# Two states per instruction in the scan stage of a state-space layer

## What was changed

Drive, scan and product by C now take two states (512 columns) in one instruction, so there are 256 steps; ScalarE still issues one exponential per state and TensorE two matmuls per pair. The rings of dA and of the drives have two pairs, and the rings of state and product two pairs, the same four states as before. The two rings of pairs for the drive fill the two PSUM banks, and dx goes to SBUF; y_sum goes from SBUF to the unused half of bankY, and x_dbl has one buffer in place of two.

```diff
-            xdbl = sb("x_dbl", [R + 2 * N, 2, QT])
+            xdbl = sb("x_dbl", [R + 2 * N, QT])
             xpad = sb("x_padded", [P, 2, QB, S + 3])
             acc = sb("conv_sum", [P, 2, QT])
             prod = sb("tap_product", [P, 2, QT])
             th = sb("tanh", [P, 2, QT])
-            gsum = sb("y_sum", [P, QT])
             spc = sb("log_rest", [P, QT])
-            NA = 3
-            dA = sb("dA", [P, NA, QT])
-            hs = sb("state", [P, 4, QT])
-            hc = sb("state_C", [P, 4, QT])
+            NA = 2
+            NH = 2
+            M = N // 2
+            dA = sb("dA", [P, NA, 2, QT])
+            hs = sb("state", [P, NH, 2, QT])
+            hc = sb("state_C", [P, NH, 2, QT])
+            dx = sb("dx", [P, QT])
             bc_d = nc.dram_tensor("bc_scratch", (NQ, 2 * N, QT), F32).ap()
             bank_x, bank_d = (ps("bank_" + n, [P, D]) for n in ("x", "dt"))
             bank_z = [ps(f"bank_z{i}", [P, D]) for i in range(2)]
             bankY = [ps(f"bankY{i}", [P, D]) for i in range(2)]
 
 
-            NX = 3
-            bank_dx = [ps(f"bank_dx{i}", [P, 2, QT]) for i in range(2)]
-            dx, bx = bank_dx[0][:, 0, :], [bank_dx[(i + 1) // 2][:, (i + 1) % 2, :] for i in range(NX)]
+            NX = 2
+            bx = [ps(f"bank_bx{i}", [P, 2, QT]) for i in range(NX)]
+            gsum = [bankY[i][:, QT:] for i in range(2)]
...
-                            if q > 0:
-                                step(q - 1, j, n)
+                            if q > 0 and n % 2 == 1:
+                                step(q - 1, j, n // 2)
...
-                    def step(q, j, n):
-                        i = (q * JD + j) * N + n
-                        if j == 0 and n == 0:
+                    def step(q, j, m):
+                        i = (q * JD + j) * M + m
+                        if j == 0 and m == 0:
                             for c4 in range(N // 4):
                                 pl.wait_ge(bc_in[c4], 16 * q + 16)
                         pl.wait_ge(sc, NA + i + 1)
                         pl.wait_ge(y_mm, i + 1)
-                        pl.tensor_tensor(hc[:, n % 4, :], hs[:, n % 4, :], BC[:, q % 2, 1, n, :],
+                        pl.tensor_tensor(hc[:, i % NH, :, :], hs[:, i % NH, :, :], BC[:, q % 2, 1, 2 * m:2 * m + 2, :],
                                          ALU.mult).then_inc(hc_ok, 1)
...
-                        pe.wait_ge(hc_ok, 4 + J * N + n + 1)
-                        pe.matmul(bankY[j % 2][:, 0:QT], ident[:, :], hc[:, n % 4, :],
-                                  start=(n == 0), stop=(n == N - 1)).then_inc(y_mm, 1)
-                        if q > 0 and N * j + n in OUT:
-                            t, jo = OUT[N * j + n]
-                            out_part(q - 1, t, (jo,))
-                        if q == NQ - 1 and j > 0 and n == N - 4:
+                        pe.wait_ge(hc_ok, NH + i + 1)
+                        for h in range(2):
+                            mm = pe.matmul(bankY[j % 2][:, 0:QT], ident[:, :], hc[:, i % NH, h, :],
+                                           start=(m == h == 0), stop=(m == M - 1 and h == 1))
+                        mm.then_inc(y_mm, 1)
+                        for n in (2 * m, 2 * m + 1):
+                            if q > 0 and N * j + n in OUT:
+                                t, jo = OUT[N * j + n]
+                                out_part(q - 1, t, (jo,))
...
                             act.wait_ge(bc_mm, q + 1)
+                            if q > 0:
+                                act.wait_ge(bc_out, 16 * q)
                             for r in (slice(0, R), slice(R, R + 2 * N)):
-                                act.activation(xdbl[r, q % 2, :], bank_x[r, 0:QT], ACT.Copy).then_inc(bc_cp, 1)
+                                act.activation(xdbl[r, :], bank_x[r, 0:QT], ACT.Copy).then_inc(bc_cp, 1)
...
                         act.wait_ge(sc, i + 1)
-
-                        act.activation(batches(dA[:, i % NA, :])[:, :, 1:S], batches(delta[:, q % 2, j, :])[:, :, 1:S],
-                                       ACT.Exp, scale=chan[:, j, n:n + 1]).then_inc(da_ok, 1)
+                        for h in range(2):
+                            n = 2 * m + h
+                            act.activation(batches(dA[:, i % NA, h, :])[:, :, 1:S],
+                                           batches(delta[:, q % 2, j, :])[:, :, 1:S],
+                                           ACT.Exp, scale=chan[:, j, n:n + 1]).then_inc(da_ok, 1)
 
...
-                            dve.wait_ge(chain, last["bx"][N - 1])
+                            dve.wait_ge(chain, last["bx"][M - 1])
                         if j == 0:
                             dve.wait_ge(dl_ok, 2 * q + 2)
                             for c4 in range(N // 4):
                                 dve.wait_ge(bc_in[c4], 16 * q + 16)
-                        last["dx"] = c.count(dve.tensor_tensor(dx, delta[:, q % 2, j, :],
+                        last["dx"] = c.count(dve.tensor_tensor(dx[:, :], delta[:, q % 2, j, :],
                                                                xc[:, q % 2, j, :], ALU.mult))
 
-                    def drive(q, j, n):
-                        i = (JD * q + j) * N + n
-                        if n == 0:
+                    def drive(q, j, m):
+                        i = (JD * q + j) * M + m
+                        if m == 0:
                             dve.wait_ge(chain, last["dx"])
                         if i >= NX:
                             dve.wait_ge(sc, NA + i - NX + 1)
-                        last["bx"][n] = c.count(dve.tensor_tensor(bx[i % NX], dx,
-                                                                  BC[:, q % 2, 0, n, :], ALU.mult))
+                        last["bx"][m] = c.count(dve.tensor_tensor(
+                            bx[i % NX][:, :, :], dx[:, :].unsqueeze(1).to_broadcast([P, 2, QT]),
+                            BC[:, q % 2, 0, 2 * m:2 * m + 2, :], ALU.mult))
 
                     def gate_y(q, j, part):
 
                         if part == 0:
-                            dve.wait_ge(y_mm, 4 + N * (JD * q + j + 1))
+                            dve.wait_ge(y_mm, NH + M * (JD * q + j + 1))
                             dve.wait_ge(yo, 2 + JD * q + j)
                             last["gate"] = c.count(dve.scalar_tensor_tensor(
-                                gsum[:, :], xc[:, q % 2, j, :], chan[:, j, CD:CD + 1], bankY[j % 2][:, 0:QT],
+                                gsum[j % 2], xc[:, q % 2, j, :], chan[:, j, CD:CD + 1], bankY[j % 2][:, 0:QT],
                                 ALU.mult, ALU.add))
                         else:
                             dve.wait_ge(chain, last["gate"])
                             g = yz[:, q % NY, j, :]
-                            dve.scalar_tensor_tensor(g, gsum[:, :], 0.5, g, ALU.mult, ALU.mult).then_inc(yo, 1)
+                            dve.scalar_tensor_tensor(g, gsum[j % 2], 0.5, g, ALU.mult, ALU.mult).then_inc(yo, 1)
...
-                        i = (JD * q + j) * N + n
+                    def step(q, j, m):
+                        i = (JD * q + j) * M + m
                         if i == 0:
                             prepare(0, 0)
                             drive(0, 0, 0)
-                        need = last["bx"][n]
+                        need = last["bx"][m]
                         before, after = divmod(JD * q + j - 1, JD), divmod(JD * q + j + 1, JD)
-                        if i >= N and n in (5, 6):
-                            gate_y(*before, n - 5)
-                        if q > 0 and N * j + n in ADD_OUT:
-                            add_out(q - 1, ADD_OUT[N * j + n])
-                        if n < N - 1:
-                            drive(q, j, n + 1)
+                        if i >= M and m in (2, 3):
+                            gate_y(*before, m - 2)
+                        for n in (2 * m, 2 * m + 1):
+                            if q > 0 and N * j + n in ADD_OUT:
+                                add_out(q - 1, ADD_OUT[N * j + n])
+                        if m < M - 1:
+                            drive(q, j, m + 1)
                         elif after[0] < NQ:
                             prepare(*after)
                             drive(*after, 0)
                         dve.wait_ge(chain, need)
-                        dve.wait_ge(da_ok, i + 1)
+                        dve.wait_ge(da_ok, 2 * (i + 1))
                         dve.wait_ge(hc_ok, i + 1)
-                        dve.tensor_tensor_scan(hs[:, n % 4, :], dA[:, i % NA, :], bx[i % NX],
+                        dve.tensor_tensor_scan(hs[:, i % NH, :, :].rearrange("p h t -> p (h t)"),
+                                               dA[:, i % NA, :, :].rearrange("p h t -> p (h t)"),
+                                               bx[i % NX][:, :, :].rearrange("p h t -> p (h t)"),
                                                0.0, ALU.mult, ALU.add).then_inc(sc, 1)
```

(31 more changed lines are left out.)

## The program it belongs to

```python
xz = x @ W_in; x_e, z = jnp.split(xz, 2, axis=-1)
xc = silu(depthwise_conv4(x_e) + conv_b)
x_dbl = xc @ W_x                       # delta_r (64), Bmat (16), Cmat (16)
delta = softplus(delta_r @ W_dt + b_dt)
deltaA = exp(delta[..., None] * A)     # A = -exp(A_log), 16 states
deltaB_x = delta[..., None] * Bmat[:, :, None, :] * xc[..., None]
H[t] = deltaA[t] * H[t-1] + deltaB_x[t]        # along the sequence
y = einsum('bldn,bln->bld', H, Cmat) + xc * D
out = (y * silu(z)) @ W_out
```

## The kernel as it stood

| | us |
|---|---|
| median of the three runs | 2032.86 |
| lowest and highest | 2017.84, 2033.81 |
| span of the profiled execution | 2014.3 |
| stretch from the first scan to the last | 574.8 |
| VectorE busy in that stretch | 560.9 |
| TensorE busy in it | 489.2 |
| GpSimd busy in it | 439.5 |
| ScalarE busy in it | 345.3 |

### Its profile

How to read it: one execution, slowest core, us unless ns; L and a number is a source line. 1 busy time by engine, 2 the same in 40 slices (tenths; PEclk the granted TensorE clock), 3 DMA queues, 4 the chain that set the end, 5 groups by cost and what they waited for, 6 DMA issues and landing times. The chain is left out here.

```text
span 2014.3 us, 26587 instructions
## 1 busy us (share of the span) xinstructions
PE 1757.6 (87%) x7634; PEld 1244.0 (62%) x7634; DVE 1300.9 (65%) x2292; ACT 955.5 (47%) x1728; POOL 540.4 (27%) x724
## 2 busy tenths in 40 slices
PE   4999999999999999559889889878870999999992
PEld 2677777777777766436447547534450788888881
DVE  4233333333333323249999999999952899999993
ACT  1222222222222222356656656655521788888881
POOL 0200000000000000328868768767723000000003
PEclk9999999999999999779979969989975999999996
DMA  8100000010000000441201201200004355363104
GB/s 292 42 22 21 22 21 21 21 42 21 21 21 21 0 0 1 112 133 54 88 28 54 94 21 55 93 1 1 1 1 178 141 198 204 126 243 133 63 27 136
DMA packets 85519, 139.71 MB, mean 69 GB/s; under 512 B 9536, under 2 KB 42448, under 8 KB 85440
## 3 DMA queue, kind: packets, MB, share of 16 engines
q1 hardware_dynamic: 80160, 121.54, 17.7%
q0 software_dynamic: 5280, 17.27, 2.6%
HBM read 214.69 MB, written 18.48 MB: 116 GB/s over the span
## 5 line engine op out<-in xcount | busy, mean ns | idle before, releaser
L808 PE MATMUL bankY<-state_C,ident 128*128 128x256 f32 x1024 | 358.6, 449 | 89.3 <-POOL state_C L727 86.0
L727 POOL TENSOR_TENSOR state_C<-state,BC_rows 128x256 f32<-128x256 f32 x512 | 391.3, 764 | 163.5 <-DVE state L1009 153.7
L1009 DVE TENSOR_TENSOR_SCAN state<-dA,bank_dx 128x256 f32<-128x256 f32 x512 | 345.1, 674 | 12.7 <-DVE bank_dx L967 7.9
L496 DVE TENSOR_REDUCE neg_max<-bankS 128x1 f32<-128x512 f32 x128 | 88.4, 691 | 390.7 <-PE bankS L336 389.1
L808 PEld LDWEIGHTS bankY<-state_C,ident 128*128 128x128 f32 x1024 | 183.8, 208 | 243.5 <-POOL state_C L727 205.1
L895 ACT ACTIVATE dA<-delta,channel_params 128x252 f32<-128x252 f32 x512 | 248.6, 502 | 131.2 <-DVE state L1009 129.0
L967 DVE TENSOR_TENSOR bank_dx<-bank_dx,BC_rows 128x256 f32<-128x256 f32 x512 | 210.8, 412 | 1.1
L287 POOL TENSOR_TENSOR q_blocks<-QT,head_parity 128x256 f32<-128x256 f32 x32 | 18.9, 613 | 694.9 <-PE bankS L336 633.9
L326 PE MATMUL bankJ<-ctxT_HL,Wk_HL 128*128 128x512 f32 x768 | 192.0, 399 | 2.2 <-DVE ctxT_HL L492 2.2
L326 PE MATMUL bankJ<-Wv_HL,ctxT_HL 128*128 128x512 f32 x768 | 191.8, 399 | 0.0
L445 ACT ACTIVATE prob<-bankS,neg_max 128x512 f32<-128x512 f32 x128 | 88.1, 688 | 201.9 <-DVE neg_max L496 201.9
(11 more groups left out here) (178 smaller groups left out, 2636.5 us busy)
## 6 DMA issues: line engine op xcount, KB each, us to landing
Ve<-in_L_ffn_V SPq DMA_DIRECT2D x23, 2048.0 KB
We<-in_L_ffn_W SPq DMA_DIRECT2D x23, 2048.0 KB
Woe<-in_L_ffn_W_out SPq DMA_DIRECT2D x23, 2048.0 KB
ctx_rows<-in_ctx SPq DMA_DIRECT2D x16, 1024.0 KB, 5.2
Win<-in_L_attn_W_in SPq DMA_DIRECT2D x64, 256.0 KB, 3.1
BC_rows<-bc_scratch SPq DMA_DIRECT2D x16, 1024.0 KB, 9.9
slot_rows_scratch<-zeros SPq DMA_DIRECT2D x1, 5888.0 KB, 17.4
slot_rows<-slot_rows_scratch SPq DMA_DIRECT2D x23, 256.0 KB, 2.7
```

What stands on the lines that cost most here:

```text
L496: dve.tensor_reduce(nmax[:, b, u:u + 1], bankS[u % 2][:, :], AX.X, ALU.max, negate=True).then_inc(s_max, 1)
L727: pl.tensor_tensor(hc[:, n % 4, :], hs[:, n % 4, :], BC[:, q % 2, 1, n, :], ALU.mult).then_inc(hc_ok, 1)
L808: pe.matmul(bankY[j % 2][:, 0:QT], ident[:, :], hc[:, n % 4, :], start=(n == 0), stop=(n == N - 1)).then_inc(y_mm, 1)
L1009: dve.tensor_tensor_scan(hs[:, n % 4, :], dA[:, i % NA, :], bx[i % NX], 0.0, ALU.mult, ALU.add).then_inc(sc, 1)
```

## Measured

The kernel now needs 7.1% more time.

The changed kernel takes 2171.81 us (median; 2160.83 to 2175.17) against 2019.12 us for the kernel before over the runs made beside it. The ratio is 1.071, with a 95% interval of 1.067 to 1.075: slower by about 150 us. The forecast was 2100 us, with a range of 2035 to 2205 us.

A forecast was written before the change was run, and what follows sets the result against it. VectorE was taken to bound the scan stage. A 26 us saving and a 30 us wait cancel; 46 us of turns plus 20 us for other work gave about +66 us, so 2100 us, range 2035 to 2205 us.

The forecast's parts named there:

- the two terms of the sum: Scan stage: 46 us for drive and product by C taking turns, plus 20 us for other work wanting turns.
- What binds the stage: Stage from first scan to last: VectorE bounds it, busy for 561 of the 575 us.
- The main cause: Drive with dx in SBUF: two SBUF operands, so it can't run beside GpSimd's product by C; 46 us over 256 pairs.
- The size of the turns: Drive and product by C: about 0.66 and 1.29 us, with gaps 2.0 us per pair against 1.82, 46 us in all.
- the bad end: Each pair: GpSimd goes first, so that drive and scan both follow it; no separate size given.
- The other two-operand work: GpSimd's tap additions and VectorE's two-operand instructions besides the drive: they want turns too, 20 us added.
- Saving and self-wait: Drive and scan: wider instructions save 26 us; the drive's wait for the scan just ahead costs some 30 us; these cancel.

## Review

### Why the prediction was right in direction and half as large as it should be

The forecast was 2100 us, by its sum 66 us above the kernel before, in a range of 2035 to 2205 us. The changed kernel took 2171.8 us, about 150 us above it. The direction and the mechanism were right, and the two terms of the sum came out about twice as large as forecast; the time lies in the range because the range was wide.

**What binds the stage: right.** VectorE was forecast to set the pace; it is busy for 681 of 715 us after the change, 561 of 575 before.

**The main cause: right.** The prediction said that the drive, reading dx and B both from SBUF, cannot run beside GpSimd's product by C. That is the main cause of the slowdown of 150 us. With everything else as changed and the drive reading a PSUM operand of the same shape in place of dx (so that dx is left out of it), the mean drive fell from 1.07 to 0.69 us, the kernel from 2171.8 to 2084.1 us and the scan stage from 714.7 to 638.5 us: 76 of the 140 us that the change had added to the stage. With dx moved to SBUF in the kernel before, one state per instruction, the kernel took 2075.9 us in one run against 2021.3, and its scan stage 60 us longer, so pairs are not needed for it. The Trainium skill, page "SBUF — State Buffer", section "SBUF: two separate sides", calls the pair of ports that VectorE shares with GpSimd an exclusive lock, held for a whole instruction, which a VectorE instruction with two SBUF inputs needs against a GpSimd one that reads SBUF. The traces agree: 145 of the 256 drives take 0.7 us, most of the others 1.5 to 1.8, and with GpSimd's product cut into two instructions the slowest drive fell from 1.77 to 1.23 us and the kernel to 2145.4 us.

**The size of the turns: the step that failed.** The prediction put the turns at 2.0 us per pair against 1.82, evenly on all 256 pairs, 46 us, and 20 us for everything else. Turns are not even, they are won or lost. A drive issued right behind its scan starts 0.03 us after the scan's end and GpSimd's product 0.07 us after it; the drive goes first, and a pair then takes 1.86 us. With another VectorE instruction between scan and drive GpSimd mostly gets the first turn, and then the drive waits for the rest of a 1.26 us product: 105 of 152 such drives took over 1 us, 4 of 104 of the others. The case named as the bad end, GpSimd first, holds for two pairs in five. The drives' sum is 273.1 us where 256 x 0.70 = 179 would be undisturbed, so this term measured 94 us, not 46.

**The other two-operand work: named but too small.** A slot of the fixed order now covers two states, so two of the next quarter's instructions often stand behind one scan, where before each had a scan of its own. The second, where it reads two SBUF operands or is the one-operand piece named below, always meets the product: of each of the three softplus pieces 12 in 24 take 1.2 to 1.4 us, the first of the two 0.3 to 0.4. Their three groups rose from 34.6 to 69.1 us, dx from 16.8 to 25.3 us; against that, y_sum times yz fell from 18.9 to 12.9 us since y_sum moved to PSUM. That is 37 us net, where the prediction had 20 us, GpSimd's tap additions included. With the drives' 94 us that makes 131 of the stage's 140 us. A run of the changed kernel with one z bank in place of two and the z gate four slots earlier shows that the place behind the scan decides: twelve dx products that had stood behind that gate fell from 1.4 us to 0.4 to 0.8 us, and the x gate (a product of two SBUF operands, tanh and the convolution's sum), which came behind it instead, rose from 0.40 to 1.39 us. One of the pieces has a single operand, and the Trainium skill, page "VectorE: DVE Perf Modes", section "Mode 2×_2P — use both read ports for one tensor", has such an operation from SBUF to SBUF read one half of its tensor through each of the two read ports. The trace agrees: it takes 0.26 us for 256 columns where two-operand ones take 0.39, and stretches to 1.17 us as they do.

**Saving and self-wait: nearly right, and they nearly cancel.** The prediction had 0.10 us saved per pair, 26 us in all, by fewer instructions, and 0.12 us lost, 30 us in all, because the ring of two lets a drive start only after the scan just ahead. Undisturbed, from the drive's start to the scan's is 0.61 us and from the scan's to the drive's 1.24 us, where another instruction starts 1.13 us after the scan: 0.11 us lost per pair. Without that loss a pair would take 1.74 us against 1.82 for two states before, 0.08 saved. The period is 1.86 us, so pairing by itself brings nothing here, and costs some 10 us.

Even with the drive's turns taken away the kernel stays 3.0% above the one before, and its stage 64 us longer. How that remainder splits among softplus pieces, dx, and 32 us more waits of the scans was read from the trace and not tried one by one.

### What to carry to other kernels

Where VectorE and GpSimd are both busy most of the time, the place of an operand is part of the schedule: keep one of the two tensor inputs of VectorE's frequent instructions in PSUM, and check what a larger tile pushes out of PSUM before counting what it saves. Where turns can't be avoided, issue the two-operand instruction directly behind the one that releases GpSimd, put nothing and above all no second two-operand instruction between them, and keep GpSimd's instructions short. What the order is worth to the whole kernel was not measured here: no run took the instructions between scan and drive away. When an experiment needs a side change to make room, run the side change alone too: here it cost 44 us and had made a right theory look wrong.

### What the runs showed that was not expected

- The turn is lost or won by some tenths of a microsecond: 0.70 us for the drive at the scan's end, 1.62 us for the one that came 0.3 us later.
- A one-operand tensor_scalar from SBUF to SBUF also waits for GpSimd: 0.26 us, or 1.17 us as the second behind a scan. The drive that follows a softplus piece then goes through at once, in 0.69 us.
- One z bank in place of two, with ScalarE's tanh of z (0.36 us) and the gate behind it four slots earlier, cost the kernel 44 us, and the scan stage 51: ScalarE waited 109 us for TensorE's z product ahead of exponentials that the scans needed, and the scans' waits for them rose from 11.7 to 55.7 us. Which of the two, the bank or the slots, does it was not tried.
- The scan of 512 columns, with dA in SBUF and the drive in PSUM, stayed within 1205 to 1222 ns in the changed kernel, whatever GpSimd did.
